# Decoder kernel, first self-attention: copies between ScalarE and VectorE, place of the key split, order of the first scores

## The edit

- ScalarE no longer copies the cross-attention's keys and values; VectorE does (adding the key bias as a `tensor_scalar`), and the matmuls for them go to VectorE's banks, keys behind the context of the third pair and values one step later.
- VectorE copies both halves of the transposed probabilities of pair 4 and the first half of those of pair 5, counted by a new semaphore; ScalarE copies pairs 0 to 3 and the second half of pair 5.
- GpSimd splits the keys behind its last mask in place of between masks, and makes the bf16 identity that VectorE made.
- TensorE computes the first pair of scores ahead of the value projection, with fewer matmuls of zeros around it (2 and 1 in place of 4 and 7).
- VectorE reads the cross-attention's mask behind its second weighting of scores in place of ahead of the first, and takes the first half of the context, and the sum of x and the output bias, later in its order.

```diff
...
         ld_taps = sem("ld_taps")
+        halves_ready = sem("halves_ready")
         v_ready = sem("v_ready")
...
+        ACT_PAIRS = PAIRS - 1
+
         NPAIR = B * HP
...
-        FIRST_Q = 2 + 2 + PAIRS + 3
+        FIRST_Q = 2 + PAIRS + 3
         B_STEPS = NPAIR + HP
...
-        C_SCORES = 2 + 2 + PAIRS + 3 + 3 * NPAIR + 2
+        C_SCORES = 2 + PAIRS + 3 + 3 * NPAIR + 2
...
             mm(ps[:, 512:512 + S], a_wk, x0T, start=True, stop=True).then_inc(act_full, 1)
-            ps = for_act()
-            for t in range(NT):
-                last = mm(ps[:, t * D:(t + 1) * D], x0T[:, t * P:(t + 1) * P], a_wv, start=True, stop=True)
-            last.then_inc(act_full, 1)
-            run_zeros(4)
+            run_zeros(2)
+
+            def values_A():
+                ps = for_act()
+                for t in range(NT):
+                    last = mm(ps[:, t * D:(t + 1) * D], x0T[:, t * P:(t + 1) * P], a_wv, start=True, stop=True)
+                last.then_inc(act_full, 1)
...
                 pe.wait_ge(ld_wx, 16)
-                ps = for_act(kq_ready, 1)
-                mm(ps[:, 0:SK], b_wk, ctxT[:, 0:SK], start=True, stop=True).then_inc(act_full, 1)
+                ps = for_dve(kq_ready, 1)
+                mm(ps[:, 0:SK], b_wk, ctxT[:, 0:SK], start=True, stop=True).then_inc(dve_full, 1)
             def values_B():
-                ps = for_act(v_ready, 1)
+                ps = for_dve(v_ready, 1)
                 for t in range(KT):
                     last = mm(ps[:, t * D:(t + 1) * D], ctxT[:, t * P:(t + 1) * P], b_wv, start=True, stop=True)
-                last.then_inc(act_full, 1)
+                last.then_inc(dve_full, 1)
...
                     pe.wait_ge(ld_cst, 16)
-                ps = for_act(probsT_ready, m + 1)
+                ps = for_act(halves_ready, 2) if m == PAIRS - 2 else for_act(probsT_ready, min(m + 1, ACT_PAIRS))
                 for k in range(2):
...
-                pe.wait_ge(probsT_ready, m + 1)
+                pe.wait_ge(probsT_ready, min(m + 1, PAIRS - 2 + m // (PAIRS - 1)))
+                if m >= PAIRS - 2:
+                    pe.wait_ge(halves_ready, m - PAIRS + 4)
                 if m == 0:
...
                 pe.wait_ge(qB2_ready, n + 1)
-                ps = for_act(probsT_ready, PAIRS + 2 * n + i + 1)
+                ps = for_act(probsT_ready, ACT_PAIRS + 2 * n + i + 1)
                 rows = slice(PR * i, PR * (i + 1))
...
                         acc[0] = for_acc(ctx_u_ready, 2 * (B + b) + g // 2 + 1)
-                    pe.wait_ge(probsT_ready, PAIRS + HPG * (m + 1))
+                    pe.wait_ge(probsT_ready, ACT_PAIRS + HPG * (m + 1))
                 for i in range(HPG):
...
                     scores_A(m)
+                if m == 0:
+                    values_A()
                 if m < 3:
-                    run_zeros((7, 5, 3)[m])
-                if m == 3:
-                    keys_B()
+                    run_zeros((1, 5, 3)[m])
                 if 2 <= m < PAIRS + 2:
                     probs_A(m - 2)
-                if m == 3:
-                    values_B()
                 if 3 <= m < PAIRS + 3:
                     context_A(m - 3)
+                if m == PAIRS - 1:
+                    keys_B()
+                if m == PAIRS:
+                    values_B()
                 if (b := turn(m, PPB + 3, PPB)) is not None:
...
-            def keys_B():
-                ps = from_pe()
-                act.wait_ge(ld_wx, 16)
-                nc.scalar.activation(kq[0][:, :], ps[:, 0:SK], ACT.Identity, bias=b_bk).then_inc(kq_ready, 1)
-
-            def values_B():
-                ps = from_pe()
-                copy(vB_tmp[:, :, :].rearrange("p t d -> p (t d)"), ps[:, 0:KT * D]).then_inc(v_ready, 1)
-
             def keys_E():
...
             def probsT_A(m):
+
                 ps = from_pe()
+                if m == PAIRS - 2:
+                    return
                 if m >= NPT:
                     act.wait_ge(probsT_used, m - NPT + 1)
-                copy(probsT[:, m % NPT, :], ps[:, :]).then_inc(probsT_ready, 1)
+                first = 512 if m == PAIRS - 1 else 0
+                copy(probsT[:, m % NPT, first:1024], ps[:, first:1024]).then_inc(probsT_ready, 1)
...
             for m in range(A_STEPS):
-                if m == 3:
-                    keys_B()
                 if 2 <= m < PAIRS + 2:
                     probsT_A(m - 2)
-                if m == 3:
-                    values_B()
                 if m < PAIRS:
...
                     layer_T(0, b)
-            act.wait_ge(probsT_ready, PAIRS)
+            act.wait_ge(probsT_ready, ACT_PAIRS)
             for s in range(-Q_AHEAD, B_STEPS):
...
                 v.tensor_scalar(neg_row[:, :], mask_row[:, :], 0.0, NEG, ALU.is_equal, ALU.mult).then_inc(mask_ready, 1)
-                dve.wait_ge(ld_cst, 16)
-                v.tensor_copy(identb[:, :], ident).then_inc(identb_ready, 1)
-
-            mask_B()
+
+            def keys_B():
+                ps = from_pe()
+                v.tensor_scalar(kq[0][:, :], ps[:, 0:SK], b_bk, None, ALU.add).then_inc(kq_ready, 1)
+
+            def values_B():
+                ps = from_pe()
+                v.tensor_copy(vB_tmp[:, :, :].rearrange("p t d -> p (t d)"), ps[:, 0:KT * D]).then_inc(v_ready, 1)
+
+            def probsT_A(m, half):
+                part = slice(512 * half, 512 * (half + 1))
+                dve.wait_ge(probs_used, m + 1) if half == 0 else dve.wait_ge(act_full, 2 + m + 1)
+                dve.wait_ge(probsT_used, m - NPT + 1)
+                v.tensor_copy(probsT[:, m % NPT, part], act_ring[(2 + m) % 2][:, part]).then_inc(halves_ready, 1)
...
-                    dve.wait_ge(probsT_ready, PAIRS + 2 * (n - 1))
+                    dve.wait_ge(probsT_ready, ACT_PAIRS + 2 * (n - 1))
                 v.tensor_tensor(qB2[:, n % 2, :], qB[:, b % 2, pair, :], ps[:, :].bitcast(BF16)[:, 0:S], ALU.add)\
...
                         weigh_A(n)
+                    if n == 1:
+                        mask_B()
                     if 1 <= n < 2 * PAIRS + 1:
                         max_A(n - 1)
-                if (b := turn(m, 5, PPB)) is not None:
-                    keep_context(b, 0, PPB * b + 2)
-                if m == PPB + 2:
+                if m == PAIRS:
+                    first_contexts = from_acc(probsT_used, 2)
+                    cut_rings(RINGS_A2)
+                    dve.wait_ge(ld_wx, 16)
+                    keys_B()
+                    probsT_A(PAIRS - 2, 0)
+                    probsT_A(PAIRS - 2, 1)
+                    probsT_A(PAIRS - 1, 0)
+                    v.tensor_copy(ctx_u[:, 0, 0, :], first_contexts).then_inc(ctx_u_ready, 1)
+                    values_B()
+                if (b := turn(m, PPB + 3, PPB)) is not None:
+                    keep_context(b, 1, PPB * (b + 1))
                     dve.wait_ge(ld_x, 16)
...
                                     .to_broadcast([P, NT, D]), ALU.add).then_inc(xb_ready, 1)
-                if (b := turn(m, PPB + 3, PPB)) is not None:
-                    cut_rings(RINGS_A2)
-                    keep_context(b, 1, PPB * (b + 1))
                     norm_A(b)
...
                     mask_A(2 * m + 1)
-                if 2 <= m < 6:
-                    split_B(0, 2 * (m - 2))
-                    split_B(0, 2 * (m - 2) + 1)
+                if m == 2:
+                    pool.wait_ge(ld_cst, 16)
+                    g_.tensor_copy(identb[:, :], ident).then_inc(identb_ready, 1)
                 if m == PAIRS:
+                    for j in range(SPLIT_STEPS):
+                        split_B(0, j)
                     values_B(0)
...
                     norm_layer(0, b)
-            pool.wait_ge(probsT_ready, PAIRS)
+            pool.wait_ge(probsT_ready, ACT_PAIRS)
             pool.wait_ge(pad_zeroed, 1)
...
                 step_B(s)
...
```

## What the kernel has to compute

```python
x = _layernorm(x + _L0_attn_ref(x, ...), axis=-1)                    # the change is here
x = _layernorm(x + _L0_xattn_ref(x, ctx_1024, ctx_1024, mask, ...), axis=-1)  # its keys and values are prepared there
...
def _L0_attn_ref(x, Wq, Wk, Wv, Wo, bo, rel_emb):     # 16 heads of 8, 256 tokens, D = 128
    q = (x @ Wq)...; k = (x @ Wk)...; v = (x @ Wv)...
    a_k = rel_emb[jnp.clip(jnp.abs(r[None, :] - r[:, None]), 0, CLIP)]
    scores = jnp.einsum('bhqd,bhkd->bhqk', q, k) * a_k
    scores = jnp.where(causal, -jnp.inf, scores)
    attn = jax.nn.softmax(scores / np.sqrt(hd), axis=-1)
    ctx = jnp.einsum('bhqk,bhkd->bhqd', attn, v)
    return ctx.reshape(b, s, h * hd) @ Wo + bo
def _L0_xattn_ref(q, k, v, mask, ...):                # 512 keys
    kh = (k @ Wk.T + bk)...; vh = (v @ Wv.T + bv)...
    ...
```

## Baseline

| what | value |
| --- | --- |
| time before, median of 3 runs | 154.11 us (153.6 to 154.66) |
| the profiled execution's own time; its span on the slowest core | 154.23 us; 152.4 us (cores: 150.3 to 152.4) |
| busy share of the span: PE, DVE, ACT, POOL | 88%, 63%, 39%, 27% |
| granted TensorE clock on the slowest core | 0.982 |
| copy of the cross-attention's keys, of its values, on ScalarE (start, length) | 19.50, 0.67 us; 21.41, 0.60 us |
| keys' last store to HBM issued; load of the stacks issued from | 29.4 us (landed 1.7 us later); 31.14 us |
| first score matmul of the cross-attention (L688) | 44.47 us |

### Its profile

The page is one execution under the profiler, slowest core; times in us unless marked ns, Lnnn a source line. Parts: engine busy times, 40 slices in busy tenths (PEclk is TensorE's granted clock), DMA queues, the critical chain, the costliest instruction groups (busy, mean ns, idle before and its releaser), DMA issues.

```text
span 152.4 us, 2711 instructions; the slowest of 8 cores (150.3 to 152.4 us)
## 1 busy us (share of the span) xinstructions
PE 134.0 (88%) x975; PEld 76.8 (50%) x975; DVE 95.6 (63%) x262; ACT 60.2 (39%) x120; POOL 40.4 (27%) x96
## 2 busy tenths in 40 slices
PE   6999979878868999999876999999999998999960
PEld 2665557454423444334243455676977562563720
DVE  1449919714789999885795864253769504765262
ACT  3207986942156599667811024131010222600210
POOL 0014264760114445432090500012531002110001
PEclk9999999999999999999999999999999999996997
DMA  4899703239500000000000299850000000000000
GB/s 104 232 301 306 238 8 105 91 95 171 234 2 0 2 0 4 0 4 0 0 0 4 76 318 305 286 234 0 0 0 4 0 0 0 0 4 0 0 0 19
DMA packets 3617, 12.01 MB, mean 79 GB/s; under 512 B 546, under 2 KB 2227, under 8 KB 3188
## 3 DMA queue, kind: packets, MB, share of 16 engines
q1 hardware_dynamic: 3172, 10.82, 23.0%
q10 hardware_dynamic: 432, 1.02, 2.3%
HBM read 10.98 MB, written 0.85 MB: 78 GB/s over the span
## 4 chain that ended last, share of the span: by engine, by line
PE 49%; DVE 15%; ACT 14%; issue 12%; DMA 5%; POOL 2%; SPq 1%; POOLq 1%; DVEq 0%; ACTq 0%
ACT sp_buf L1181 6%; DMA mask_col<-in_mask_t 5%; PE act_ring L535 4%; PE bank L535 3%; PE bank L960 3%; PE bank L721 3%; ACT pt_buf L1131 3%; PE bank L688 3%; PE act_ring L988 3%; PE bank L977 3%; PE act_ring L706 3%; PE act_ring L742 2%; DVE maxB L1492 2%; ACT pt_buf L1201 2%; PE bank L1017 2%
## 5 line engine op out<-in xcount | busy, mean ns | idle before, releaser
L1492 DVE TENSOR_REDUCE maxB<-bank 128x1 f32<-128x512 f32 x32 | 19.9, 683 | 1.9 <-PE bank L688 1.4
L535 PE MATMUL act_ring<-identb 128*128 128x512 bf16 x46 | 14.5, 425 | 0.0
L1181 ACT ACTIVATE sp_buf<-sp_buf,neg_max 128x128 f32<-128x128 f32 (+1 forms) x32 | 11.9, 445 | 6.1 <-DVE neg_max L1471 6.0
L535 PE MATMUL bank<-identb 128*128 128x512 bf16 x42 | 10.5, 379 | 0.0
L688 PE MATMUL bank<-kh_buf,qv_buf 64*128 64x512 bf16 x32 | 8.9, 384 | 1.7 <-DVE maxB L1492 1.1
L1471 DVE TENSOR_REDUCE neg_max<-sp_buf 128x2 f32<-128x512 f32 (+1 forms) x12 | 8.1, 678 | 3.0 <-POOL sp_buf L1905 3.0
L1905 POOL TENSOR_SCALAR_AFFINE_SELECT sp_buf<-sp_buf 128x256 f32<-128x256 f32 (+1 forms) x12 | 5.7, 483 | 15.6 <-DVE sp_buf L1463 15.6
L2022 POOL TENSOR_TENSOR rstd<-var_eps,minus_half 128x2 f32<-128x2 f32 x3 | 2.1, 696 | 28.7 <-DVE var_eps L1789 11.9
L706 PE MATMUL act_ring<-qB,kh_buf 64*128 64x256 bf16 x64 | 9.6, 270 | 0.0
L576 PE MATMUL bank<-zero_tile 128*128 128x512 bf16 x26 | 8.0, 448 | 1.2 <-DVE zero_tile L1425 1.2
L1201 ACT ACTIVATE big<-act_ring 128x1024 f32<-128x1024 f32 x8 | 8.2, 1022 | 1.7 <-PE act_ring L706 1.3
(11 more groups left out here) (321 smaller groups left out, 270.5 us busy)
## 6 DMA issues: line engine op xcount, KB each, us to landing
big<-in_light_consts SPq DMA_DIRECT2D x1, 2596.5 KB, 12.4
early<-in_w_light SPq DMA_DIRECT2D x1, 1920.0 KB, 17.7
wf<-in_w_ffn SPq DMA_DIRECT2D x1, 1024.0 KB, 8.2
wr<-in_w_routed SPq DMA_DIRECT2D x1, 899.0 KB, 14.0
early<-in_w_xattn SPq DMA_DIRECT2D x1, 841.5 KB, 9.1
kh_buf<-k_dram SPq DMA_DIRECT2D x4, 192.0 KB
cst<-in_consts ACTq DMA_DIRECT2D x1, 544.0 KB, 7.1
wf<-in_w_ffn SPq DMA_DIRECT2D x1, 512.0 KB, 11.5
```

The source lines that it names most:

```text
L535: mm(bank[:, 0:512].rearrange("p (k n) -> p k n", n=P), identb[:, :], identb[:, :].rearrange("p (o n) -> p o n", o=1).to_broadcast([P, 512 ...
L1181: last = nc.scalar.activation(probs[:, n % 4, k * keys:(k + 1) * keys], scores[:, n % NSC, k * keys:(k + 1) * keys], ACT.Exp, bias=neg_max ...
L1492: v.tensor_reduce(maxB[:, b, t, 2 * pair + i:2 * pair + i + 1], ps[:, :], AX.X, ALU.max)\
```

## Measured

Faster: a run takes 2.9% less time than it did.

The changed kernel takes 149.71 us (149.35 to 150.0) beside 154.3 us for the kernel before on the same chip: a ratio of 0.971, 95% interval 0.967 to 0.975, 4.5 us less. Executions in which the cores of a die were granted a lower clock are left out of every time here. The span of the slowest core falls from 152.4 to 148.1 us.

A forecast was written before the change was run, and what follows sets the result against it. The prediction held the self-attention to be bound by ScalarE; 1.5 us from an earlier start and 2.5 us behind the first exponential made 4.0 us, giving 150.1 us, 148.9 to 151.9 with 8 chances in 10.

The forecast's parts named there:

- the forecast sum: Whole kernel: 1.5 us from the earlier start and 2.5 us behind the first exponential, together 4.0 us.
- VectorE stands for the mask while the first scores are ready: Start of self-attention: VectorE stands 2.03 us before the cross-attention's mask lands; exponentials from near 10.7 us, 1.5 us gained.
- the stretch shrinks to 18.2: First exponential to the context's second half: 18.2 us in place of 20.7, 2.5 us more gained.
- the 15.5 us up to the end of the last exponential: ScalarE in the self-attention: 4.9 + 6.8 + 4 x 0.95 = 15.5 us of work up to the last exponential.
- The tail of 2.7 us behind the last exponential: Self-attention's end: transposes, half copy, context of pairs 4 and 5, and VectorE's postponed copies, about 2.7 us.
- The gain behind the start is ScalarE's copies, given away: Self-attention: about 18.7 of 20.7 us are ScalarE's work, so its lighter load brings 2.5 us.
- VectorE's half copies take 1.5 us off ScalarE: Self-attention's probabilities: ScalarE keeps four copies of 0.95 us before its last exponential and a half copy behind, from six.
- All that follows shifts with it: Behind the self-attention: everything is a chain that shifts with the 4.0 us gained.
- The keys arrive in time; slack shrinks by some 3 us: Cross-attention's keys: stacks land slightly earlier, the scores needing them move from 44.5 to 40.5; slack shrinks but holds.
- 28.6 forecast: GpSimd's split of the keys: from about 24.3, in 0.7 + 1.3 + 0.7 + 1.3 us, ends near 28.6 against 29.4.
- The way to the other side: Cross-attention: pressed-together split, stores and stack loads land after 45 us, giving about 155.5 us; slower by over 1%: 0.03.

## Review

### Why the prediction was right

The main cause of the 4.5 us is a shorter path through the self-attention, in four parts. They are read from the kernel before, the changed one, and two kernels between them: the changed kernel with every copy put back on ScalarE in its late place, and the changed kernel with only the copies of the probabilities put back.

| part | stretch | us |
| --- | --- | --- |
| first scores earlier, mask read later | span's start to first exponential, mean of the cores: 11.86 to 10.63 | 1.2 |
| keys and values out of the middle of the loop | first exponential to first cross-attention scores, 32.2 to 30.8 | 1.4 |
| the copies of keys and values to VectorE | the same, 30.8 to 29.8 | 1.1 |
| half copies of the probabilities to VectorE | the same, 29.8 to 29.5 | 0.3 |

The second and third lines are a change of place and one of engine, of the same two copies. The parts add up to 4.0 us, as much as was forecast (150.1 us; 149.71 measured), and at the low end of what the interval of the ratio allows (3.9 to 5.2 us). The first exponential differs between executions: its mean over the cores was 11.86, 12.01 and 12.16 us in three kernels with the old start, and 10.60 to 10.81 in five with the new one. On the slowest cores of the two profiled executions it moves by 1.5 us, and the spans differ by 4.3. That the forecast sum came so close is in part luck: behind the first exponential it counted 0.6 us too little gain, and further on it left out a loss of 0.4 us.

- *VectorE stands for the mask while the first scores are ready; exponentials will start near 10.7 us, 1.5 us earlier.* Right in the main: 10.72 on the slowest core; in the mean of the cores 1.2 us earlier. With the start changed alone the kernel took 152.37 us in place of 154.19, and the stretch to the context's second half kept its 20.72 us. The cross-attention's mask still ends a wait of VectorE on five of the eight cores (up to 1.14 us), only with less behind it.
- *Of the 20.7 us from the first exponential to the context's second half, 18.7 are ScalarE's work; the stretch shrinks to 18.2.* Right in sign, but 17.6 measured: 3.1 us less in place of 2.5. The term that was off is the 15.5 us up to the end of the last exponential, which took 14.9 (10.72 to 25.62) with no idle time in it. It added up recorded lengths of the exponentials and 0.95 us for each copy. But the copy that starts at 15.48 and is recorded with 1.00 us is followed by the next exponential at 16.39, so a copy costs 0.91, and an exponential's group, too, is less than its recorded length. The Trainium skill (ScalarE: Activation LUTs, What ACT_TABLE_LOAD costs) states that back-to-back ACTIVATEs overlap by about 93 ns; the rows agree (15.48 + 1.00 - 16.39 = 0.09 us). The tail of 2.7 us behind the last exponential was exactly 2.7 (25.62 to 28.32).
- *The gain behind the start is ScalarE's copies, given away.* Only in part; this is the step of the mechanism that missed. The prediction left two microseconds of ScalarE's idle time unexplained. With every copy back on ScalarE but keys and values in their late places the kernel still took 151.25 us, and the stretch was 1.4 us shorter than before. The wait was a chain over three engines, each of which works in its own order (a pair holds two chunks of scores, pair 4 chunks 8 and 9): ScalarE's copy of the keys frees the ring for the values' matmul; TensorE computes the scores of pair 4 only behind that matmul; VectorE weights chunk 8 of these before it takes the maximum of chunk 7; and ScalarE cannot go on without that maximum. Moving the values' matmul and copy alone behind those scores (with the split out of the way) took the wait from 1.54 to 0.24 us (1.34 in the kernel before) and the stretch from 20.72 to 19.37 us, with no work removed. Moving only GpSimd's split took nothing (154.11 us), though GpSimd did hold two masks up for it.
- *VectorE's half copies take 1.5 us off ScalarE.* This was inside the prediction's count of four full copies before the last exponential, and its tail was sized rightly. Their worth alone is small: with them back on ScalarE the stretch from the first exponential to the context's second half grew by 0.37 us, as ScalarE otherwise stands 1.35 us for TensorE's transposes there.
- *All that follows shifts with it.* Nearly; a loss of 0.4 us stood at nothing in the sum. The stretch from the context's second half to the first cross-attention scores grew from 11.51 to 11.92 us, between VectorE's addition of x and the output bias, newly put there, and the reciprocals. What causes this is not settled: with GpSimd's work moved away it stayed; with all copies back on ScalarE it was 11.51 again, the addition still in its new place. With only the copies of the probabilities back it was 11.81, and there VectorE's addition itself took 1.29 us in place of 0.45, beside an addition of GpSimd. Behind the first cross-attention scores both kernels take 107.9 us.
- *The keys arrive in time; slack shrinks by some 3 us.* They do, but the slack shrinks by 4.1 us: from the issue of the stack loads to the scores that need them it was 13.3 us before (31.14 to 44.47) and is 9.2 now. The split ends at 29.1 us (28.6 forecast, though 24.3 and its four lengths of 4.0 us together give 28.3), the stack loads are issued at 31.05 us, only 0.1 earlier than before, and the scores that need them start at 40.24 with no wait for a DMA. With only GpSimd's split moved, the loads were issued only at 34.93 us and the scores still followed in the usual rhythm at 45.07, 10.1 us later; 9.2 us are enough in the changed kernel, and how much less would be was not tried. The way to the other side, stacks landing after 45 us, did not come about.

### What to carry to other kernels

When an engine on the critical path stands idle in the middle of a loop, follow the chain of waits through every in-order queue before moving its work to another engine: here 1.4 us came from where a matmul of the next stage and its copy stood, and none from the blocked GpSimd that the timeline showed just as clearly. Handing an engine's last copies to another gains little if it waits for their input anyway: 0.3 us here. Wait for inputs that are needed only later (a mask for the next stage) behind the first work that does not need them; here that was one part of a start worth 1.2 us and was not tried alone.

### What the runs showed of the hardware

- Two kernels had a VectorE operation on SBUF alone start while GpSimd's 128x512 float32 addition (1.27 us) ran, and both times it ended within 0.2 us of that operation's end plus its own usual length: 1.29 us for the addition that otherwise takes 0.45, and 1.68 us for the two normalisations that otherwise take 0.60. Where VectorE's addition started first (28.92 us, GpSimd's at 29.05, in the changed kernel), it took its 0.45 us and GpSimd's was recorded with 1.45. The Trainium skill (SBUF — State Buffer, section on SBUF's two separate sides) describes a port pair shared by the two engines that the first to start holds for its whole instruction while the other blocks, when VectorE's operation has two SBUF inputs or runs in a two-port mode; these three cases agree with it, the ends within 0.2 us.
- Moving GpSimd's addition off one such meeting put it on another: the first cross-attention scores came 12.99 us after the context's second half in place of 11.93 on core 0, and 14.36 us after it on two other cores.
